# Moving four copies out of PSUM from ScalarE to VectorE in a fused Mamba and FP4 feed-forward kernel

## The chip, the cores and the metric

The kernel runs on the 8 cores of one Trainium2 chip. Each core takes two of the 16 sequences (512 tokens) and all of the weights; the cores exchange nothing. The metric is the device time of the slowest core in microseconds. Before the change its median is 94.48 us over 3 runs (94.43 to 94.72).

## The reference, cut to what matters

For the input x the program computes x + mamba(xn) + ffn(xn), with xn the layer norm of x (width 128).

```
mamba: x_in, z = split(xn @ in_proj.T);  x_in = silu(causal_conv4(x_in) + conv_b)
       delta, B, C = split(x_in @ x_proj.T);  dt = softplus(delta @ dt_proj.T + b)
       h[t] = exp(dt[t] * A) * h[t-1] + dt[t] * B[t] * x_in[t]     (256 channels x 16 states)
       y[t] = sum_s h[t,s] * C[t,s] + D * x_in[t];   out = (y * silu(z)) @ out_proj.T
ffn:   q(v) = v in blocks of 16, scaled by max|v|/6 and rounded to the FP4 grid, scaled back
       h = silu(q(xn) @ q(w_gate).T) * (q(xn) @ q(w_up).T);   out = q(h) @ q(w_down).T
```

The hidden width of the feed-forward part is 352. Everything is float32.

## The kernel before, in words

All five engines have their program written out by hand as one straight list of instructions, and semaphores alone tie them together. What stands earlier in an engine's list runs earlier on it; there is no planner.

The recurrence is worked in 8 steps n = 0 to 7 (2 halves of the channels, 4 groups of 4 states). For every step ScalarE computes four exponentials into PSUM (`expo`, L330), VectorE runs four scans of 512 tokens over them (`scan`, L554), TensorE turns the states (`turn_states`, L717), ScalarE copies them out (`move_turned`, L337) and TensorE sums them against the diagonal C (`sum_states`, L742). The products of u and B that the scans add are made by GpSimd for steps 1 to 7 (`times_b`, L687, two instructions of 128x1024 a step) from rows of B that SP's queue spreads over the partitions (L284). For step 0 VectorE makes them itself from PSUM (`first_dbx`, L543).

The feed-forward part is threaded through these steps. Weights and xn are quantised early by VectorE and GpSimd. TensorE turns the quantised weights of w_down into the bank `y_ps[1]` (`turn_down`, L825) and the quantised x into `y_ps[0]` (L748). In step 0, behind the fourth exponential and the second softplus (L391), ScalarE's `move_down_xq` copies both out: three copies of 128 columns into `downT` (L400), which raise `moved_ffn` to 3, and one of 512 columns into `xqT` (L403), which raises `moved["xqT"]`. Then `silus` loads the SiLU table, works the two halves of z (L410), the four tiles of the gate (L413), and loads the table of the exponential again.

TensorE begins step 0's feed-forward products when both semaphores are up:

```
pe.wait_ge(moved["xqT"], 1)
ffn_in_proj("gate", 0, gate_bank(0), gateT, moved_ffn, 3)
ffn_in_proj("gate", 3, gate_bank(3), gateT, moved["z"], 2)
ffn_in_proj("up", 0, up_bank(0), upT, moved["z"], 1)
```

The first gate product writes `y_ps[1]`, the bank of the turned w_down. The fourth gate product needs the bank of the second z half. Four gate and four up products follow one another (L754 in the trace, a helper's line), and behind them in TensorE's list stand the first transposes of the states. VectorE, behind its fourth scan, waits for each up product, multiplies it with the gate (`times_up`, L561), and then goes on with the scans of step 1. Between the scans of step 1 it takes the largest of the hidden state's blocks (L585), and behind them their small scale (L221), in step 2 the reciprocal (L222) and its factor (L223), on which GpSimd waits for the quotients (L225) ahead of its products for step 4. Most of these small operations are helpers, so that one line serves the weights, x and the hidden state.

Of the kernel before, what the change touches and what calls it, by code (L numbers as in the profile page):

```python
# [21 lines left out]
P = 128  # L22
# [16 lines left out]
HCHUNKS = [(0, 128), (128, 128), (256, 96)]  # L39
# [11 lines left out]
def mamba_ffn_program(nc, x, in_proj_w, conv_w, conv_b, x_proj_w, dt_proj_w, dt_proj_b, A_log, D,  # L51
# [11 lines left out]
    with ExitStack() as ctx:  # L63
        def sb(name, shape, dt=F32):
            return ctx.enter_context(nc.sbuf_tensor(name, shape, dt))

        def bank(name):
            return ctx.enter_context(nc.psum_tensor(name, [P, 512], F32))

        def sem(name):  # L70
            return ctx.enter_context(nc.semaphore(name))


        y_ps = [bank(f"y_ps{h}") for h in range(HALVES)]
# [28 lines left out]
        downT = sb("downT", [P, 3, P])  # L103
# [11 lines left out]
        xqT = sb("xqT", [P, TOK])  # L115
# [43 lines left out]
        turned_ffn = sem("turned_ffn")  # L159
# [6 lines left out]
        moved_ffn = sem("moved_ffn")  # L166
# [11 lines left out]
        made = {k: sem(f"made_{k}") for k in ("xnT", "x", "bc", "delta", "xqT", "z", "gate", "up", "hq", "y", "out")}  # L178
        moved = {k: sem(f"moved_{k}") for k in ("xnT", "bc", "xqT", "z", "gate", "hq")}
# [31 lines left out]
        def seqs(ap):  # L211
            return ap.rearrange("p (b t) -> p b t", b=SEQS)
# [101 lines left out]
        def _(act):  # L314
# [4 lines left out]
            def expo(n, j):  # L319

                half, s, m = n // NSG, SG * (n % NSG) + j, SG * n + j
                if m == 0:
                    act.wait_ge(a_ready, 1)
                    act.wait_ge(dA_zeroed, 1)
                if n % NSG == 0 and j == 0:
                    act.wait_ge(dt_done, half + 1)
                if m >= 2:
                    act.wait_ge(scan_done, m - 1)
                cols = lambda t: seqs(t)[:, :, 1:SEQ]
                act.activation(cols(dA_ps[j % 2][:, :]), cols(dt[:, half, :]), ACT.Exp,  # L330
                               scale=A_col[:, half, s:s + 1]).then_inc(exp_done, 1)

            def move_turned(n, q):
                act.wait_ge(turned, 4 * n + q + 1)
                if q == 0 and n >= 2:
                    act.wait_ge(summed, n - 1)
                act.copy(hT[:, n % 2, 4 * q:4 * q + 4, :].rearrange("p o d -> p (o d)"),  # L337
                         turn_ps[q % 2][:, :]).then_inc(hT_moved, 1)
# [12 lines left out]
            for k in range(TAPS):  # L351
# [4 lines left out]
                last = act.activation(tap_nat[:, k, :], in_nat[:, 0, :], ACT.Copy, scale=conv_col[:, 0, k:k + 1])  # L356
# [15 lines left out]
            for d in range(HALVES):  # L372
                last = act.activation(D_diag[:, d, :], ident[:, :], ACT.Copy, scale=D_col[:, d:d + 1])
# [14 lines left out]
            def softplus_1():  # L388
                act.preload_act_table_set("softplus")
                act.wait_ge(made["delta"], 2)  # L390
                act.activation(dt[:, 1, :], misc_ps[0][:, :], ACT.Softplus, bias=dtb_col[:, 1:2]).then_inc(dt_done, 1)  # L391

            def move_gate_up(m):
                act.wait_ge(turned_ffn, m + 1)
                act.copy((gateT, upT)[m][:, :], turn_ps[1 - m][:, 0:HID]).then_inc(moved_ffn, 1)

            def move_down_xq():
                act.wait_ge(turned_ffn, 3)
                for c, (_, n) in enumerate(HCHUNKS):
                    last = act.copy(downT[0:n, c, :], y_ps[1][0:n, c * P:c * P + P])  # L400
                last.then_inc(moved_ffn, 1)
                act.wait_ge(made["xqT"], 1)
                act.copy(xqT[:, :], y_ps[0][:, :]).then_inc(moved["xqT"], 1)  # L403

            def silus():

                act.preload_act_table_set("silu_and_others")
                for i, e in enumerate((1, 0)):
                    act.wait_ge(made["z"], i + 1)
                    act.activation(silu_z[:, e, :], misc_ps[e][:, :], ACT.Silu).then_inc(moved["z"], 1)  # L410
                for t in range(TILES):
                    act.wait_ge(made["gate"], t + 1)
                    act.activation(hid[:, t, :], gate_bank(t)[:, 0:HID], ACT.Silu).then_inc(moved["gate"], 1)  # L413
                act.preload_act_table_set("natural_log_exp_and_others")

            def move_hq(c):
                w = HCHUNKS[c][1]
                act.wait_ge(made["hq"], c + 1)
                act.copy(hqT[0:w, c, :], hq_bank(c)[0:w, :]).then_inc(moved["hq"], 1)

            def move_yT(half):
                act.wait_ge(summed, (NSG, STEPS - 1)[half])
                if half:
                    act.wait_ge(made["y"], 1)
                act.copy(yT[:, :], y_ps[half][:, :]).then_inc(yT_moved, 1)

            for n in range(STEPS):
                expo(n, 0)
                expo(n, 1)
                if n == 0:  # L430
                    move_gate_up(0)
                    move_gate_up(1)
                else:
                    move_turned(n - 1, 0)
                    move_turned(n - 1, 1)
                if n == 5:
                    move_yT(0)
                if n == 6:
                    move_hq(2)
                expo(n, 2)  # L440
                if n == 7:
                    move_turned(n - 1, 2)
                    move_turned(n - 1, 3)
                expo(n, 3)
                if n == 0:
                    softplus_1()
                    move_down_xq()
                    silus()
                elif n < 7:
                    move_turned(n - 1, 2)  # L450
                    move_turned(n - 1, 3)
                if n == 5:
                    move_hq(0)
                    move_hq(1)
# [4 lines left out]
        def _(dve):  # L459
# [66 lines left out]
            for q in range(2):  # L526
                last = dve.memset(seqs(dA_ps[q][:, :])[:, :, 0:1], 0.0)
# [17 lines left out]
            def scan(n, j):  # L545
# [6 lines left out]
                if j == 0 and n >= 3:  # L552
# [2 lines left out]
                                       data1=dbx[n % 3][:, j, :], initial=0.0, op0=ALU.mult, op1=ALU.add  # L555
                                       ).then_inc(scan_done, 1)

            def times_up(t):
                dve.wait_ge(made["up"], t + 1)
                dve.wait_ge(moved["gate"], t + 1)  # L560
                dve.tensor_tensor(hid[:, t, :], hid[:, t, :], up_bank(t)[:, 0:HID], ALU.mult).then_inc(hid_done, 1)  # L561
# [27 lines left out]
            for n in range(STEPS):  # L589
                for j in range(SG):  # L590
                    if n == 0 and j % 2 == 0:
                        first_dbx(j)
                        first_dbx(j + 1)
                    scan(n, j)
                    if n == 5 and j == 3:
                        gate_0()
                    if n == 7 and j == 1:

                        times_c(0)
                        times_c(1)  # L600
                        dve.wait_ge(multiplied, 2)
                        dve.tensor_tensor(prod[:, 0, :], prod[:, 0, :], prod[:, 1, :], ALU.add).then_inc(multiplied, 1)
                    if n == 1 and j % 2 == 1:
                        largest_hid(j // 2)
                    if n == 2 and j == 1:
                        dve.wait_ge(qh_v, 3)
                        small_rcp(dve, qh_scale).then_inc(qh_v, 1)
                        dve.wait_ge(qh_v, 4)
                        small_shrink(dve, qh_scale).then_inc(qh_v, 1)
                    if n == 2 and j == 3:  # L610
                        dve.wait_ge(dt_done, 2)
                        dve.tensor_tensor(u[:, 1, :], dt[:, 1, :], x_in[:, 1, :], ALU.mult).then_inc(u_done[1], 1)
                    if n == 3 and j == 1:
                        dve.wait_ge(qh_p, 1)
                        exponent(dve, *H_[2:]).then_inc(qh_v, 1)
                    if n == 3 and j == 3:
                        dve.wait_ge(qh_v, 6)
                        step_up(dve, *H_[2:]).then_inc(qh_v, 1)
                    if n == 4 and j == 3:
                        dve.wait_ge(qh_v, 7)  # L620
                        step_off(dve, *H_[2:]).then_inc(qh_v, 1)
                if n == 0:
                    for t in range(TILES):
                        times_up(t)
                if n == 1:
                    dve.wait_ge(qh_v, 2)
                    small_scale(dve, qh_scale).then_inc(qh_v, 1)
# [334 lines left out]
```

## Time and profile before

| | |
|---|---|
| median of 3 runs | 94.48 us (94.43 to 94.72) |
| the profiled execution's own time | 94.14 us |
| its longest span (core 6) | 92.3 us; the cores lie between 90.0 and 92.3 |
| busy time of PE / DVE / ACT / POOL on core 6 | 71.9 / 73.3 / 59.9 / 57.5 us |
| DVE's share of the span | 79% |
| DMA | 9.56 MB, mean 104 GB/s |

The profile is that of the slowest core; the other cores were profiled in the same execution. PE is TensorE, DVE VectorE, ACT ScalarE, POOL GpSimd, SP the queue of SyncE. An instruction counts as busy from its start to its end, also while it is held up inside. The idle time in front of an instruction is put down to the engine or transfer whose semaphore came last.

### The profile page before, as it was taken

The numbers are of one execution on the slowest core, as the hardware profiler recorded it, in microseconds if no ns is written. First come the engines' busy times: TensorE is split into PE (matmuls) and PEld (weight loads), VectorE is DVE, ScalarE is ACT, GpSimd is POOL, SyncE is SP. The second block draws the span as 40 slices with busy tenths as digits, with TensorE's granted clock in tenths as the row PEclk, the third lists the DMA queues.
The fourth block names the chain that finished last, engine by engine and source line by source line (L and its number), as shares of the span: only waits on it lengthen the run. The fifth ranks groups of instructions, "written<-read, shape, count | busy, mean of one in ns | idle before, by whom it ended". The sixth has DMA issues, their size and how long they took to land.

```text
span 92.3 us, 1503 instructions; the slowest of 8 cores (90.0 to 92.3 us)
## 1 busy us (share of the span) xinstructions
PE 71.9 (78%) x569; PEld 49.1 (53%) x569; DVE 73.3 (79%) x98; ACT 59.9 (65%) x105; POOL 57.5 (62%) x36
## 2 busy tenths in 40 slices
PE   3952999999599998987297089697595897998370
PEld 2220975532234534665285077586493896985260
DVE  0078274997978780499999999999999989999960
ACT  5012552979914999998755757687978999772000
POOL 6600017309799894992970879999589999930000
PEclk9999999999999999999759755799999999999999
DMA  1979910000018799868970000049000000000004
GB/s 36 274 183 248 408 75 0 0 0 0 0 28 232 236 176 344 209 181 277 312 300 32 0 7 0 0 105 346 11 0 0 0 0 0 7 0 0 0 0 114
DMA packets 6258, 9.56 MB, mean 104 GB/s; under 512 B 1510, under 2 KB 4556, under 8 KB 6124
## 3 DMA queue, kind: packets, MB, share of 16 engines
q1 hardware_dynamic: 5980, 9.22, 33.0%
q10 hardware_dynamic: 272, 0.26, 0.9%
q8 instruction: 4, 0.07, 0.3%
q14 instruction: 2, 0.02, 0.1%
HBM read 8.07 MB, written 1.41 MB: 103 GB/s over the span
## 4 chain that ended last, share of the span: by engine, by line
POOL 32%; DMA 17%; PE 14%; issue 13%; DVE 9%; ACT 5%; SPq 5%; POOLq 3%; DVEq 0%
POOL dbx L687 27%; DMA b_rows<-bc_rows_dram 8%; DMA conv_col<-in_L_attn_conv_w 8%; PE misc_ps L754 5%; DVE dbx L570 4%; DVE hs L554 4%; PE dA_ps L770 3%; POOL fp_quotients L235 3%; POOL fp_quotients L225 3%; POOLq L63 3%; PE misc_ps L877 2%; SPq L295 2%; DMA bc_rows_dram<-bc_rows 2%; PE y_ps L748 1%; ACT L380 1%
## 5 line engine op out<-in xcount | busy, mean ns | idle before, releaser
L687 POOL TENSOR_TENSOR dbx<-u,b_rows 128x1024 f32<-128x1024 f32 x14 | 34.9, 2522 | 3.9 <-DMA b_rows<-bc_rows_dram 3.3
L554 DVE TENSOR_TENSOR_SCAN hs<-dA_ps,dbx 128x512 f32<-128x512 f32 x32 | 37.0, 1203 | 0.5 <-ACT dA_ps L330 0.3
L717 PE MATMUL turn_ps<-ident,hs 128*128 128x128 f32 x112 | 18.5, 316 | 9.5 <-DVE hs L554 9.1
L330 ACT ACTIVATE dA_ps<-dt,A_col 128x510 f32<-128x510 f32 x32 | 21.7, 693 | 4.7 <-DVE hs L554 4.6
L717 PEld LDWEIGHTS turn_ps<-ident,hs 128*128 128x128 f32 x112 | 15.6, 200 | 12.4 <-DVE hs L554 10.5
L337 ACT COPY hT<-turn_ps 128x512 f32<-128x512 f32 x28 | 15.3, 588 | 3.5 <-PE turn_ps L717 3.4
L742 PE MATMUL y_ps<-hT,c_diag 128*32 128x128 f32 x224 | 8.9, 311 | 0.0
L225 POOL TENSOR_TENSOR fp_quotients<-fp_values,ffn_scale 128x1120 f32<-128x1120 f32 x1 | 2.1, 2096 | 9.8 <-DVE ffn_scale L223 9.8
L742 PEld LDWEIGHTS y_ps<-hT,c_diag 128*32 128x32 f32 x224 | 7.0, 148 | 1.4 <-issue 0.5
L760 PE MATMUL misc_ps<-ident 128*128 128x512 f32 x4 | 3.8, 1101 | 1.5 <-POOL ident L648 1.5
L463 DVE BATCH_NORM_STATS2 stats<-x_sb 128x6 f32<-128x128 f32 x4 | 0.9, 281 | 4.9 <-DMA x_sb<-in_L_attn_x 4.9
L225 POOL TENSOR_TENSOR fp_quotients<-fp_values,qh_scale 128x1408 f32<-128x1408 f32 x1 | 2.6, 2588 | 3.2 <-DVE qh_scale L223 3.2
L561 DVE TENSOR_TENSOR fp_values<-fp_values,misc_ps 128x352 f32<-128x352 f32 x3 | 1.6, 521 | 3.8 <-PE misc_ps L754 3.6
L570 DVE TENSOR_TENSOR dbx<-hs,b_rows 128x512 f32<-128x512 f32 x4 | 4.1, 1056 | 0.0
L754 PE MATMUL misc_ps<-xnT,inT 128*128 128x512 f32 x6 | 3.7, 704 | 0.0
L229 POOL TENSOR_TENSOR qx<-qx,qx_step 128x512 f32<-128x512 f32 x1 | 2.3, 2277 | 2.3 <-DVE qx_step L228 2.3
L754 PE MATMUL misc_ps<-xnT,convT 128*128 128x512 f32 x8 | 3.6, 592 | 0.0
L235 POOL TENSOR_TENSOR fp_quotients<-fp_quotients,qh_scale 128x1408 f32<-128x1408 f32 x1 | 2.6, 2593 | 1.6 <-DVE fp_quotients L233 1.6
L770 PE MATMUL dA_ps<-dtwT,xp_nat 128*128 128x256 f32 x8 | 3.4, 571 | 0.0
L872 PE MATMUL misc_ps<-downT,hqT 128*128 128x128 f32 (+1 forms) x24 | 3.0, 274 | 0.0
L342 ACT ACTIVATE rstd<-meanvar 128x4 f32<-128x4 f32 x1 | 0.2, 206 | 4.2 <-DVE meanvar L466 4.2
L224 DVE TENSOR_REDUCE ffn_scale<-fp_values 128x70 f32<-128x1120 f32 x1 | 1.3, 1319 | 2.0 <-DMA fp_values<-in_L_ffn_w_down 2.0
(148 smaller groups left out, 130.8 us busy)
## 6 DMA issues: line engine op xcount, KB each, us to landing
b_rows<-bc_rows_dram SPq DMA_DIRECT2D x10, 512.0 KB, 6.8
c_diag_dram<-c_diag SPq DMA_DIRECT2D x1, 1024.0 KB, 6.4
c_diag<-c_diag_dram SPq DMA_DIRECT2D x2, 512.0 KB, 10.0
x_sb<-in_L_attn_x SPq DMA_DIRECT2D x1, 256.0 KB, 4.1
dtw_nat<-in_L_attn_dt_proj_w ACTq DMA_DIRECT2D x1, 256.0 KB, 3.8
xp_nat<-in_L_attn_x_proj_w SPq DMA_DIRECT2D x1, 256.0 KB, 5.1
in_nat<-in_L_attn_in_proj_w SPq DMA_DIRECT2D x1, 256.0 KB, 5.2
out<-x_sb SPq DMA_DIRECT2D x2, 128.0 KB, 1.9
```

The costliest lines, as they stand in the source:

```text
L225: by_rcp = lambda eng, sc, src, q: eng.tensor_tensor(blk(q), blk(src), wide(sc, 2), ALU.mult)
L235: by_scale = lambda eng, sc, q: eng.tensor_tensor(blk(q), blk(q), wide(sc, 1), ALU.mult)
L330: act.activation(cols(dA_ps[j % 2][:, :]), cols(dt[:, half, :]), ACT.Exp, scale=A_col[:, half, s:s + 1]).then_inc(exp_done, 1)
L337: act.copy(hT[:, n % 2, 4 * q:4 * q + 4, :].rearrange("p o d -> p (o d)"), turn_ps[q % 2][:, :]).then_inc(hT_moved, 1)
L554: dve.tensor_tensor_scan(out=hs[n % 3][:, TOK * j:TOK * j + TOK], data0=dA_ps[j % 2][:, :], data1=dbx[n % 3][:, j, :], initial=0.0, op0=AL ...
L570: dve.tensor_tensor(prod[:, j, :], hs[(STEPS - 1) % 3][:, TOK * j:TOK * j + TOK], c_rows[:, j, :], ALU.mult).then_inc(multiplied, 1)
L687: pool.tensor_tensor(dbx[n % 3][:, 2 * p:2 * p + 2, :], u[:, half, :].unsqueeze(1).broadcast_to([P, 2, TOK]), b_rows[:, SG * sg + 2 * p:SG ...
L717: last = pe.transpose(turn_ps[q % 2][:, o * P:o * P + P], cols[:, 4 * q + o, :], ident[:, :])
L742: last = pe.matmul(y, lhsT=by_off(c_diag[:, sg, :])[:, off, :], rhs=hT[:, n % 2, off, :], start=False, stop=(n in (NSG - 1, STEPS - 2) and ...
L754: last = pe.matmul(ps, lhsT=l, rhs=r, start=(k == 0), stop=(k == len(lhs) - 1))
L760: pe.matmul(misc_ps[0][:, :], lhsT=ident[:, :], rhs=ident[:, :].unsqueeze(1).broadcast_to([P, TILES, P]), start=True, stop=True)
L770: return pe.matmul(dA_ps[0][:, DI * kb:DI * kb + DI], lhsT=xp_nat[:, c, kb * P:kb * P + P], rhs=dtwT[:, c, :], start=(c == 0), stop=(c == 1))
```

## The change

`move_down_xq` is taken out of ScalarE's list and put into VectorE's: behind the fourth scan of step 0 and ahead of its waits for the up products. On VectorE the copy of the turned x comes first and the three copies of w_down behind it. The semaphores that they raise are the same, and no other engine's list is touched.

```diff
--- before.py
+++ after.py
@@ -394,14 +394,6 @@
                 act.wait_ge(turned_ffn, m + 1)
                 act.copy((gateT, upT)[m][:, :], turn_ps[1 - m][:, 0:HID]).then_inc(moved_ffn, 1)
 
-            def move_down_xq():
-                act.wait_ge(turned_ffn, 3)
-                for c, (_, n) in enumerate(HCHUNKS):
-                    last = act.copy(downT[0:n, c, :], y_ps[1][0:n, c * P:c * P + P])
-                last.then_inc(moved_ffn, 1)
-                act.wait_ge(made["xqT"], 1)
-                act.copy(xqT[:, :], y_ps[0][:, :]).then_inc(moved["xqT"], 1)
-
             def silus():
 
                 act.preload_act_table_set("silu_and_others")
@@ -444,7 +436,6 @@
                 expo(n, 3)
                 if n == 0:
                     softplus_1()
-                    move_down_xq()
                     silus()
                 elif n < 7:
                     move_turned(n - 1, 2)
@@ -554,6 +545,14 @@
                 dve.tensor_tensor_scan(out=hs[n % 3][:, TOK * j:TOK * j + TOK], data0=dA_ps[j % 2][:, :],
                                        data1=dbx[n % 3][:, j, :], initial=0.0, op0=ALU.mult, op1=ALU.add
                                        ).then_inc(scan_done, 1)
+
+            def move_down_xq():
+                dve.wait_ge(made["xqT"], 1)
+                dve.tensor_copy(xqT[:, :], y_ps[0][:, :]).then_inc(moved["xqT"], 1)
+                dve.wait_ge(turned_ffn, 3)
+                for c, (_, n) in enumerate(HCHUNKS):
+                    last = dve.tensor_copy(downT[0:n, c, :], y_ps[1][0:n, c * P:c * P + P])
+                last.then_inc(moved_ffn, 1)
 
             def times_up(t):
                 dve.wait_ge(made["up"], t + 1)
@@ -620,6 +619,7 @@
                         dve.wait_ge(qh_v, 7)
                         step_off(dve, *H_[2:]).then_inc(qh_v, 1)
                 if n == 0:
+                    move_down_xq()
                     for t in range(TILES):
                         times_up(t)
                 if n == 1:
```

## Rows read from the trace of the kernel before

**Rows 1.** Cores: span from first to last instruction, mean granted clock.
```profile
core 4: 92.0 us, clock 0.943
...
core 6: 92.3 us, clock 0.945
```

**Rows 2.** Busy time by stretch on core 6: length, then each engine.
```profile
38.00:77.00 39.00, 29.54 (x357) 24.65 (x356) 38.25 (x38) 31.24 (x54) 31.77 (x14) 0.87 0.30 99
```

**Rows 3.** Timeline, core 6, VectorE: start, duration, instruction, idle before and its releaser.
```profile
31.99 2.33 DVE L554 TENSOR_TENSOR_SCAN hs<-dA_ps,dbx 128x512 f32<-128x512 f32 x2
37.96 0.52 DVE L561 TENSOR_TENSOR fp_values<-fp_values,misc_ps 128x352 f32<-128x352 f32 x1 [3.64 <-PE misc_ps L754]
...
40.18 2.33 DVE L554 TENSOR_TENSOR_SCAN hs<-dA_ps,dbx 128x512 f32<-128x512 f32 x2
...
46.34 1.60 DVE L221 TENSOR_SCALAR qh_scale<-qh_scale 128x88 f32<-128x88 f32 x1
47.86 2.33 DVE L554 TENSOR_TENSOR_SCAN hs<-dA_ps,dbx 128x512 f32<-128x512 f32 x2
```

**Rows 4.** Timeline, core 6, ScalarE from 30 to 41 us.
```profile
32.96 0.58 ACT L400 COPY downT<-y_ps 128x128 f32<-128x128 f32 x3
33.42 0.60 ACT L403 COPY xqT<-y_ps 128x512 f32<-128x512 f32 x1
...
35.34 1.08 ACT L410 ACTIVATE silu_z<-misc_ps 128x512 f32<-128x512 f32 x2
...
37.37 0.48 ACT L413 ACTIVATE fp_values<-misc_ps 128x352 f32<-128x352 f32 x1
...
39.16 1.30 ACT L330 ACTIVATE dA_ps<-dt,A_col 128x510 f32<-128x510 f32 x2
```

**Rows 5.** Timeline, core 6, TensorE: the gate and up products, two instructions each.
```profile
34.08 0.85 PE L754 MATMUL y_ps<-gateT,xqT 128*128 128x352 f32 x2
...
36.47 0.86 PE L754 MATMUL misc_ps<-gateT,xqT 128*128 128x352 f32 x2 [0.35 <-ACT silu_z L410]
37.17 0.76 PE L754 MATMUL misc_ps<-upT,xqT 128*128 128x352 f32 x2
37.76 0.76 PE L754 MATMUL y_ps<-upT,xqT 128*128 128x352 f32 x2
```

**Rows 6.** VectorE's groups by shape, core 6: count, busy us, mean ns, idle before.
```profile
L543 DVE TENSOR_TENSOR dbx<-u,y_ps 128x512 f32<-128x512 f32 x1 | 0.7, 689 | 0.6 <-PE y_ps L831 0.6
...
L228 DVE TENSOR_SCALAR qx_step<-qx_step 128x512 f32<-128x512 f32 x1 | 0.4, 427 | 0.0
...
L223 DVE TENSOR_SCALAR qh_scale<-qh_scale 128x88 f32<-128x88 f32 x1 | 0.2, 205 | 0.0
```

**Rows 7.** Timeline, core 6, GpSimd.
```profile
30.81 4.67 POOL L687 TENSOR_TENSOR dbx<-u,b_rows 128x1024 f32<-128x1024 f32 x2 [0.26 <-DMA b_rows<-bc_rows_dram]
...
43.20 4.68 POOL L687 TENSOR_TENSOR dbx<-u,b_rows 128x1024 f32<-128x1024 f32 x2 [1.82 <-DMA b_rows<-bc_rows_dram]
51.10 2.59 POOL L225 TENSOR_TENSOR fp_quotients<-fp_values,qh_scale 128x1408 f32<-128x1408 f32 x1 [3.22 <-DVE qh_scale L223]
```

**Rows 8.** Timeline, core 4: VectorE, TensorE, GpSimd at the same places.
```profile
32.87 2.33 DVE L554 TENSOR_TENSOR_SCAN hs<-dA_ps,dbx 128x512 f32<-128x512 f32 x2
...
38.09 0.76 PE L754 MATMUL misc_ps<-upT,xqT 128*128 128x352 f32 x2
...
45.17 2.38 POOL L687 TENSOR_TENSOR dbx<-u,b_rows 128x1024 f32<-128x1024 f32 x1 [0.41 <-DMA b_rows<-bc_rows_dram]
...
47.26 0.35 DVE L221 TENSOR_SCALAR qh_scale<-qh_scale 128x88 f32<-128x88 f32 x1
```

**Rows 9.** Timeline, core 0: VectorE's L221 of the hidden state.
```profile
45.21 2.30 DVE L221 TENSOR_SCALAR qh_scale<-qh_scale 128x88 f32<-128x88 f32 x1
```

**Rows 10.** Timeline, core 6: a GpSimd product and a VectorE instruction beside it.
```profile
13.55 2.10 POOL L225 TENSOR_TENSOR fp_quotients<-fp_values,ffn_scale 128x1120 f32<-128x1120 f32 x1 [9.76 <-DVE ffn_scale L223]
...
15.05 0.75 DVE L509 TENSOR_SCALAR conv_x<-misc_ps,conv_col 128x512 f32<-128x512 f32 x1 [1.59 <-PE misc_ps L754]
```

## The prediction

> **What bounds the kernel now.** I read four views in this order. First the spans of the cores: in the profiled execution core 6 is last with 92.3 us and core 4 has 92.0 [rows 1]. The execution's own time is 94.14 us, so 1.84 us lie around the longest span; the median of the other runs is 94.48, 0.34 above it. I make the sum against 94.14 and add its difference to 94.48.
>
> Second the busy time by stretch: from 38 to 77 us VectorE is busy 38.25 of 39.00 us [rows 2]. Behind the gate and up products VectorE is the bound: what makes it begin later there moves the end, unless a wait counted as busy takes the delay up.
>
> Third the stretch around the change. VectorE ends its fourth scan at 31.99 + 2.33 = 34.32 and is idle 3.64 us until the first up product (37.96) [rows 3]. So the copies look free there. But ScalarE, before the change, has made them by 33.42 + 0.60 = 34.02 [rows 4], and TensorE starts the first gate product at 34.08 [rows 5]: VectorE comes free after the point at which the copies are already done. ScalarE matters a second time: its SiLUs of z run 35.34 to 36.42, and the fourth gate product, which needs the bank that they free, starts at 36.47 after a pause of 0.35 us [rows 4, 5].
>
> Fourth, the instruction that decides how much of a delay arrives. The small scale of the hidden state's quantisation (L221, 128x88) takes 1.60 us from 46.34 on core 6 [rows 3], while a TENSOR_SCALAR of the same shape (L223) takes 205 ns [rows 6]. It ends at 47.94, and GpSimd's pair of products that runs beside it ends at 43.20 + 4.68 = 47.88 [rows 7]. On core 4 it takes 0.35 us and ends at 47.61, GpSimd's product at 45.17 + 2.38 = 47.55 [rows 8]. Both times 0.06 us behind GpSimd: VectorE is held there until GpSimd's instruction is over. GpSimd's start at 43.20 is set by a transfer of B rows (1.82 us of idle before it [rows 7]), which the change does not touch. So on core 6 the next scan (47.86) starts when GpSimd allows it, and VectorE may come to L221 up to 1.60 - 0.20 = 1.40 us later at no cost. Core 4 has only 0.15 us of such cover. The cover differs from core to core: on core 0 L221 takes 2.30 us [rows 9].
>
> The Trainium skill says why ("SBUF — State Buffer", Who interferes with whom): VectorE shares one port pair with GpSimd, a 2-port VectorE instruction needs it, and whoever comes second blocks for the whole instruction. The trace agrees with the two ends just given.
>
> **The change, part by part.**
>
> *Removed from ScalarE:* three copies of downT (32.96) and one of xqT, to 34.02 [rows 4]: 1.06 us, of which 0.08 overlap with the second softplus, so 0.98. The table load and the z SiLUs come earlier by that: SiLUs end near 36.42 - 0.98 = 35.44. The wait for z before the fourth gate product goes.
>
> *Added to VectorE:* four copies from PSUM, behind the fourth scan. No row shows a VectorE copy from PSUM. Nearest: L543, 512 columns with one operand in PSUM, 0.69 us [rows 6]; L561, 352 columns, 0.52 [rows 3]. That is 0.17 us per 160 columns, so 128 columns cost 0.69 - 0.41 = 0.28. Successive instructions overlap by 0.08 (L221 ends at 47.94, the next scan starts at 47.86 [rows 3]). Sum: 0.61 + 0.20 + 0.20 + 0.28 = 1.29 us. Low end: 0.43 for xqT (L228, 512 columns from SBUF) and 0.205 for each downT piece (L223) [rows 6]: 0.35 + 0.125 + 0.125 + 0.205 = 0.81. High end: L509 reads PSUM in 0.75 us [rows 10], 0.06 more than L543; so 0.75 and 0.34 each with no overlap, 1.77. I take 1.29, since L543 and L561 read PSUM in just this stretch.
>
> The Trainium skill speaks for the slower rate too ("VectorE: DVE Perf Modes", Why PSUM operands drop a tier): fp32 from PSUM moves one element per cycle. An estimate from its 0.96 GHz is 0.53 us of streaming for xqT, against 0.27 at two per cycle; the row of 0.69 fits the first with a fixed part of 0.16, so nearer 1.29 than 0.81.
>
> *What waits.* The copies start at 34.32 - 0.08 = 34.24 and end at 35.53; TensorE follows 0.06 later (as 34.02 to 34.08), at 35.59, 1.51 us later than now. Both semaphores are needed, since the first gate product writes the bank that holds the turned down weights. Behind it in TensorE's order stand all gate and up products, then the transposes of the states. The first product behind a pause takes 0.70 (36.47 to 37.17), each further one 0.59 (37.17 to 37.76) [rows 5]; with no stall for z the first up product starts at 35.59 + 0.70 + 3 x 0.59 = 38.06. Now it is 37.17: the delay is 0.89 us, 0.62 given back. VectorE's four up products and its next scan (now 40.18) move by 0.89, to 41.07.
>
> *ScalarE behind it.* The fourth gate product starts at 37.47 in place of 36.47, so its SiLU goes from 37.37 to about 38.37; 1.79 us later (39.16 - 37.37 [rows 4]) the exponentials begin, at 40.16, the first done at 40.81, before 41.07. Cover 0.26 us; without it the excess would be added. Queues: no DMA is moved. SP is passed by nothing; GpSimd's products up to 47.88 read only scans that are already done.
>
> *What arrives at the end.* Core 6: L221 is reached at 47.23, still ends at 47.94: nothing. Core 4: its fourth scan ends at 32.87 + 2.33 = 35.20, so TensorE starts at 35.20 - 0.08 + 1.29 + 0.06 = 36.47 and the first up product at 38.94 for 38.09 [rows 8]: 0.85 later. L221 is reached at 48.11 and, with GpSimd done, ends at 48.32 in place of 47.61: 0.71 us. Behind it VectorE is as full as on core 6, and GpSimd's quotients (51.10 on core 6, 3.22 us of waiting for VectorE [rows 7]) follow VectorE, so it stays. Core 4's span becomes 92.7 us, and it is the slowest: 92.71 - 92.3 = 0.41 us. Time of this execution 94.55; against the median 94.48 + 0.41, **94.9 us** (+0.4%).
>
> With the low end of the copies (0.49 us less) core 4 ends at 92.2 and core 6 remains slowest: no change. With the high end (0.48 more) core 4 reaches 93.2: +0.9. A gain is excluded by the rows: the start of TensorE may slip 0.62 us for nothing, to 34.70, and the four copies would have to fit in 0.40 us, half of the low end.
>
> **Rivals.**
> 1. *All hidden.* The slowest core is one with cover like core 0 or 6, and none without cover passes it. For it: the spread of L221, and on cores with such cover nothing of the delay is left. Against it: at 0.85 us of shift one core of eight here already passes. Time 94.48.
> 2. *All paid.* In the executions that are timed, the slowest core is one whose GpSimd is done before VectorE reaches L221, as on core 4 but for 0.15 us. Time 94.48 + 0.85 to 0.89, 95.35. Against it: here the last core is a held one.
> 3. *VectorE held at the copies.* If a copy from PSUM were also held behind GpSimd, whose products for step 1 run from 30.81 to 35.48 [rows 7], it would start up to 35.48 - 34.24 = 1.24 us later. With 0.89 that makes 2.13 on core 6, 0.73 past the cover of 1.40, and on core 4 up to 1.24 more than 0.41. Time 95.2 to 96.1. By the same section of "SBUF — State Buffer" in the Trainium skill, an instruction with at most one SBUF operand outside 2-port modes is not held. Against this rival stands L509, which reads PSUM: it ran 15.05 to 15.80 while GpSimd ran 13.55 to 15.65 and took 0.75 us [rows 10]; had it been held it would have ended past 16.2.
> 4. *Faster (the other side).* ScalarE's 0.98 us turn out to be the path: the stall for z goes, the copies on VectorE are done by 34.64, so that the gate products start no later than 34.70. It decides at 0.40 us for the four copies; the most it gives is 0.62 on a core that is not held, 93.9; on core 6 nothing, since L221 waits for GpSimd all the same. The row of 0.43 for one copy of 512 columns alone speaks against it.
>
> **How the numbers follow.** A measurement here tells about 0.3% (0.28 us) from no change. Forecast 0.50 (own range 94.5 to 95.35; a third of it, 0.17, lies within 0.3%, 0.33 above), rival 1 0.25, rival 2 0.15, rival 3 0.04, rival 4 0.06. Faster 0.06, same 0.17 + 0.25 = 0.42, slower 0.33 + 0.15 + 0.04 = 0.52. The range 94.3 to 95.5 takes in rivals 1 and 2 and leaves out 3 and 4 for the most part.
>
> **What would show each step.** On VectorE a group of four copies of about 0.69 and 0.28 us each behind the fourth scan; TensorE's first gate product 1.3 to 1.6 us later than now, with no wait for z before the fourth; idle of VectorE before the first up product about 3.2 us; L221 shorter by some 0.9 us on cores where it was over 1.1, and at 0.2 on the slowest core. The prediction is wrong if the gate products start before 34.7 on core 6, if the exponentials and not the up products hold the first scan of the second group, or if the delay of 0.89 appears whole at the end of a core whose L221 had 1.4 us to give.

## The result, and the profile after

The changed kernel takes 95.15 us (median), the kernel before 94.59 over the same number of runs; the ratio is 1.0056 with a 95% interval of 1.0029 to 1.0084. In time that is 0.53 us more (0.27 to 0.79); 94.9 us, 0.41 more, was forecast. The change makes the kernel slower, by half a per cent. The ratios, here and below, leave out executions that took over 1.5% longer than the fastest of their kernel or showed one die's cores at a lower granted clock: four of the changed kernel's 20 (96.08 to 99.27 us), one of e5's 12 and three of e4's six.

The cores of the profiled execution (span, mean granted clock):

```profile
core 0: 93.4 us, clock 0.945
...
core 4: 92.9 us, clock 0.963
```

Core 0 is last now. VectorE's timeline on it (start, duration, instruction, idle before) answers to [rows 3]:

```profile
33.50 2.33 DVE L545 TENSOR_TENSOR_SCAN hs<-dA_ps,dbx 128x512 f32<-128x512 f32 x2
35.75 0.66 DVE L551 COPY xqT<-y_ps 128x512 f32<-128x512 f32 x1
36.33 0.67 DVE L554 COPY downT<-y_ps 128x128 f32<-128x128 f32 x3
40.38 0.52 DVE L560 TENSOR_TENSOR fp_values<-fp_values,misc_ps 128x352 f32<-128x352 f32 x1 [3.38 <-PE misc_ps L754]
...
42.60 2.33 DVE L545 TENSOR_TENSOR_SCAN hs<-dA_ps,dbx 128x512 f32<-128x512 f32 x2
...
48.76 0.20 DVE L221 TENSOR_SCALAR qh_scale<-qh_scale 128x88 f32<-128x88 f32 x1
48.88 2.33 DVE L545 TENSOR_TENSOR_SCAN hs<-dA_ps,dbx 128x512 f32<-128x512 f32 x2
```

The four copies stand behind the fourth scan and take 35.75 to 37.00, 1.25 us. The idle time that they were to use has hardly gone: 3.38 us in front of the first up product, where there were 3.64. What VectorE waits for moved with the copies. TensorE on the same core, answering to [rows 5]:

```profile
37.15 0.83 PE L754 MATMUL y_ps<-gateT,xqT 128*128 128x352 f32 x2 [1.53 <-DVE downT L554]
...
39.00 0.75 PE L754 MATMUL misc_ps<-gateT,xqT 128*128 128x352 f32 x2
39.59 0.76 PE L754 MATMUL misc_ps<-upT,xqT 128*128 128x352 f32 x2
```

TensorE is idle 1.53 us for the copy of downT. The pause of 0.35 in front of the fourth gate product is gone: no wait stands in that row any more. Counted from the end of the fourth scan (35.83), the first up product starts 3.76 us later; before, on core 6, it was 37.17 - 34.32 = 2.85. So 0.91 us arrive at VectorE. ScalarE, answering to [rows 4], is not the bound:

```profile
35.75 1.09 ACT L402 ACTIVATE silu_z<-misc_ps 128x512 f32<-128x512 f32 x2
...
39.79 0.46 ACT L405 ACTIVATE fp_values<-misc_ps 128x352 f32<-128x352 f32 x1
...
41.57 1.30 ACT L330 ACTIVATE dA_ps<-dt,A_col 128x510 f32<-128x510 f32 x2
```

Two exponentials take 1.30 and the first of them about 0.69 (the mean of one), so it ends at 42.26; the scan starts at 42.60, when the up products are done. Last, L221 and GpSimd. On core 0 L221 takes 0.20 us at 48.76, and GpSimd on it was done at 45.55 + 2.34 = 47.89:

```profile
45.55 2.34 POOL L687 TENSOR_TENSOR dbx<-u,b_rows 128x1024 f32<-128x1024 f32 x1 [0.28 <-DMA b_rows<-bc_rows_dram]
52.12 2.59 POOL L225 TENSOR_TENSOR fp_quotients<-fp_values,qh_scale 128x1408 f32<-128x1408 f32 x1 [4.23 <-DVE qh_scale L223]
```

Only core 4 is still held at L221, for 0.87 us; VectorE's timeline there:

```profile
47.32 0.87 DVE L221 TENSOR_SCALAR qh_scale<-qh_scale 128x88 f32<-128x88 f32 x1
48.12 1.21 DVE L545 TENSOR_TENSOR_SCAN hs<-dA_ps,dbx 128x512 f32<-128x512 f32 x1
```

In the execution before five of the eight cores took between 0.35 and 2.30 us for L221, three 0.20 or 0.21. In this one it is one core held and seven at 0.20 or 0.21. On all eight cores the first up product is multiplied 4.55 or 4.56 us behind the fourth scan; before, it was 3.45 to 3.92.

### The profile page after: what moved, and what is told of

Read it like the earlier page. It is cut to its first block, busy times and chain, and to the rows that moved or that the text cites. A ratio compares the mean times of both kernels' runs of the same rounds, so it can differ in the third digit from the quotient of the medians.

```text
span 93.4 us, 1503 instructions; the slowest of 8 cores (90.6 to 93.4 us)
## 1 busy us (share of the span) xinstructions
PE 71.5 (77%) x569; PEld 49.2 (53%) x569; DVE 73.3 (78%) x102; ACT 59.4 (64%) x101; POOL 57.5 (62%) x36
## 4 chain that ended last, share of the span: by engine, by line
DMA 28%; POOL 25%; PE 13%; issue 11%; DVE 9%; ACT 5%; SPq 3%; POOLq 3%; DVEq 0%
POOL dbx L687 20%; DMA b_rows<-bc_rows_dram 13%; DMA xp_nat<-in_L_attn_x_proj_w 9%; DMA c_diag_dram<-bc_rows 5%; PE misc_ps L754 5%; DVE dbx L569 4%; DVE hs L545 4%; PE dA_ps L770 3%; POOL fp_quotients L235 3%; POOL fp_quotients L225 3%; POOLq L63 2%; PE misc_ps L877 2%; DMA bc_rows_dram<-bc_rows 2%; ACT L380 1%; SPq L284 1%
## 5 line engine op out<-in xcount | busy, mean ns | idle before, releaser
L717 PE MATMUL turn_ps<-ident,hs 128*128 128x128 f32 x112 | 17.6, 305 | 8.8 <-DVE hs L545 8.4
L717 PEld LDWEIGHTS turn_ps<-ident,hs 128*128 128x128 f32 x112 | 14.9, 199 | 11.7 <-DVE hs L545 9.7
L748 PE MATMUL turn_ps<-ident,dtw_nat 128*128 128x128 f32 x4 | 1.1, 431 | 4.0 <-DMA xp_nat<-in_L_attn_x_proj_w 4.0
L748 PEld LDWEIGHTS turn_ps<-ident,dtw_nat 128*128 128x128 f32 x4 | 0.7, 216 | 5.5 <-DMA xp_nat<-in_L_attn_x_proj_w 5.5
L534 DVE TENSOR_TENSOR dbx<-u,turn_ps 128x512 f32<-128x512 f32 x2 | 1.4, 686 | 2.5 <-PE turn_ps L831 2.5
```

The lines of the kernel that those rows point to most:

```text
L717: last = pe.transpose(turn_ps[q % 2][:, o * P:o * P + P], cols[:, 4 * q + o, :], ident[:, :])
```

## The experiments

Theory: what costs is that the gate products start later, as VectorE comes free behind the time at which ScalarE had made the copies; part of the 0.9 us is hidden where GpSimd holds VectorE at L221. Rivals: VectorE's 1.25 us of extra work is the cost by itself; the hold at L221 hides nothing; the copies are free in VectorE's idle time and the loss is something else. Ratios are to the kernel before, with their 95% intervals; differences in us are taken from the ratios unless medians are named.

### The cover taken away: L221 moved, without and with the change

e1 is the kernel before, e2 the changed one, both with this edit:

```diff
                     if n == 2 and j == 1:
+                        dve.wait_ge(qh_v, 2)
+                        small_scale(dve, qh_scale).then_inc(qh_v, 1)
                         dve.wait_ge(qh_v, 3)
                         small_rcp(dve, qh_scale).then_inc(qh_v, 1)
...
-                if n == 1:
-                    dve.wait_ge(qh_v, 2)
-                    small_scale(dve, qh_scale).then_inc(qh_v, 1)
```

Expected of e1: 

> The kernel before, with VectorE's small scale of the hidden state (L221) taken from ahead of step 2's first scan to behind its second. Theory (VectorE is held at L221 until GpSimd's products are done, and that is the cover which swallowed part of the delay): VectorE goes straight on to the scans of step 2, L221 takes 0.2 us on every core, cores like 0 and 6 end 1.2 to 2 us earlier, and the slowest core becomes one that was hardly held: 0.4 to 0.6 us below the kernel before, 94.0. Rival (the hold is only a look of the record, or GpSimd or a transfer holds the next step anyway): the same time as before, 94.5.

Measured: 93.62 us, ratio 0.9879 (0.9841 to 0.9917): 1.15 us faster, 1.02 by the medians. A second time (e7): 93.57 us, 1.12 faster by the medians. On record both runs have one and the same ratio and interval, so the ratio does not count as two.

Expected of e7: 

> e1's kernel once more, on this chip and beside these: the base of the differences in this group. Every theory: the first up product 3.64 us behind the fourth scan, time 93.6 to 93.7.

VectorE in e1, on its last core (core 0):

```profile
46.44 0.86 DVE L585 TENSOR_REDUCE qh_scale<-fp_values 128x44 f32<-128x704 f32 x1
47.22 2.33 DVE L554 TENSOR_TENSOR_SCAN hs<-dA_ps,dbx 128x512 f32<-128x512 f32 x2
49.46 0.18 DVE L221 TENSOR_SCALAR qh_scale<-qh_scale 128x88 f32<-128x88 f32 x1
```

and GpSimd on it:

```profile
45.80 2.37 POOL L686 TENSOR_TENSOR dbx<-u,b_rows 128x1024 f32<-128x1024 f32 x1 [0.24 <-DMA b_rows<-bc_rows_dram]
```

VectorE goes from the second reduction straight to the scan at 47.22, while GpSimd works until 48.17. In the old place L221 would have been held here until about then. The two scans, each with one operand in PSUM and one in SBUF, take 2.33 us beside it, as they do everywhere: they are not held. L221 takes 0.18 us behind GpSimd's end. The rival that the hold is only a look of the record falls. The gain was about twice what I had expected (0.4 to 0.6): the sum had taken one execution, in which a core with hardly any hold stood 0.3 us behind the last one.

Expected of e2: 

> The changed kernel with the same move of L221. Theory: with no cover anywhere the whole delay of the gate products arrives on every core, so this lies 0.85 to 0.89 us above e1, about 94.9, and no more than 0.3 us below the changed kernel, whose slowest core is not held any more. Rival (the delay is taken up somewhere else behind step 1): it lies over e1 by the 0.5 us by which the change lies over the kernel before, or less.

Measured: 94.33 us, ratio 0.9964 (0.9938 to 0.9990). Against e1 that is 0.0085, 0.80 us (0.71 by the medians), near the 0.85 to 0.89 of the theory; the 0.5 of the rival is not excluded by the intervals alone. The stages decide: VectorE on e2's core 2

```profile
32.27 2.33 DVE L545 TENSOR_TENSOR_SCAN hs<-dA_ps,dbx 128x512 f32<-128x512 f32 x2
...
39.15 0.52 DVE L560 TENSOR_TENSOR fp_values<-fp_values,misc_ps 128x352 f32<-128x352 f32 x1 [3.38 <-PE misc_ps L753]
...
49.87 0.70 DVE L222 RECIPROCAL qh_scale<-qh_scale 128x88 f32<-128x88 f32 x1
```

has the first up product 39.15 - 34.60 = 4.55 us behind the fourth scan and the reciprocal 15.27 behind it, and all eight cores show 4.55. In e1 these are 3.45 to 3.71 on the eight cores and, on the core shown, 49.68 - 35.33 = 14.35 (the reciprocal starts at 49.68, the fourth scan ended at 35.33). So 0.9 us arrive at the reciprocal, and behind it nothing gives: from its start to the end of the last scan it is 35.64 to 35.76 us on all eight cores of all ten profiled executions. When a core ends is therefore set by when its fourth scan ends and by how far behind it the reciprocal starts. The first of these alone lies between 33.06 and 35.83 in the one execution of the changed kernel.

The other half of the expectation missed: e2 lies 0.0092 (0.87 us) below the changed kernel, not 0.3 at most. The two profiled executions do not show why. The reciprocal starts 15.26 or 15.27 us behind the fourth scan in e2 and 15.29 or 15.30 on seven cores of the changed kernel; only core 4, with 15.97, was held. I take it that more cores are held in other executions. For it speaks the mean span of all eight cores over the executions that the ratios use, 92.10 us in the changed kernel and 91.79 in e2; no trace shows it.

### The order of the gate products: the start moved, the work left

e3 is the changed kernel with this edit (SiLUs in the same order, the waits of the up products set to it); e5 is e3 with L221 moved as well.

```diff
-                    ffn_in_proj("gate", 0, gate_bank(0), gateT, moved_ffn, 3)
                     ffn_in_proj("gate", 1, gate_bank(1), gateT, dbx_first, 3)
                     ffn_in_proj("gate", 2, gate_bank(2), gateT, dbx_first, 4)
+                    ffn_in_proj("gate", 0, gate_bank(0), gateT, moved_ffn, 3)
```

Expected of e3: 

> The changed kernel with the gate products in the order of tiles 1, 2, 0, 3, the SiLUs of the gate in the same order, so that only the third product, which writes the bank of the turned down weights, waits for the three copies of downT. The copies stay on VectorE. Theory (what costs is the start of the products, not VectorE's work): TensorE starts 0.06 us behind the copy of xqT, 0.6 us earlier than in the changed kernel, first up product only 0.27 us later than in the kernel before; most of that is covered: 94.5 to 94.7. Rival (the 1.25 us of work that VectorE has more is the cost): as the changed kernel, 95.1.

Measured: 94.99 us, ratio 1.0057 (1.0023 to 1.0091): as slow as the changed kernel. By time the theory's number missed. VectorE on core 0, the last:

```profile
32.52 2.33 DVE L545 TENSOR_TENSOR_SCAN hs<-dA_ps,dbx 128x512 f32<-128x512 f32 x2
34.77 0.67 DVE L551 COPY xqT<-y_ps 128x512 f32<-128x512 f32 x1
35.35 0.67 DVE L554 COPY downT<-y_ps 128x128 f32<-128x128 f32 x3
38.75 0.52 DVE L560 TENSOR_TENSOR fp_values<-fp_values,misc_ps 128x352 f32<-128x352 f32 x1 [2.73 <-PE misc_ps L754]
...
47.13 1.34 DVE L221 TENSOR_SCALAR qh_scale<-qh_scale 128x88 f32<-128x88 f32 x1
```

The step itself did what was expected: the first up product comes 38.75 - 34.85 = 3.90 us behind the fourth scan on every core, 0.65 sooner than in the changed kernel. But the last core is held again, 1.34 us at L221, behind GpSimd; five others are held for 0.42 to 2.38 us. GpSimd on core 0:

```profile
43.73 4.68 POOL L687 TENSOR_TENSOR dbx<-u,b_rows 128x1024 f32<-128x1024 f32 x2 [2.28 <-DMA b_rows<-bc_rows_dram]
```

Its start is set by when the rows of B came (2.28 us of waiting), and this can hide what the order gave. That is why e5 takes the hold away.

Expected of e5: 

> e3's order of the gate products together with e2's place of L221: all four copies on VectorE, TensorE starts behind the copy of xqT alone, and no hold is left to hide or to add anything. Theory (what costs is the start of the products): the first up product stands 3.90 us behind the fourth scan, 0.26 more than in the kernel before with L221 moved, 0.65 less than in e2; so 0.26 above that kernel and 0.65 below e2, about 93.9. Rival (the copies' 1.25 us of work on VectorE is the cost, which e3's time would allow): as e2, 94.3 to 94.4.

Measured: 93.98 us, ratio 0.9928 (0.9896 to 0.9961), 0.0049 (0.46 us) above e7 in the same group, 0.0036 below e2. The first up product is 3.89 to 3.93 us behind the fourth scan on all eight cores. The position is the theory's, the time lies between the two claims. The mean span of the eight cores, which depends less on which core happens to be last, is nearer to the theory: over the executions that the ratios use it is 90.94 us in e7, 91.24 in e5 and 91.79 in e2, which ran in the other group. That is 0.30 above e7, where the theory said 0.26, and 0.55 below e2, where it said 0.65.

### One part alone

e8 moves only the copy of xqT to VectorE; e6 only the three of downT, with e5's order. Both have L221 moved. The edit of e6, whose `move_down` holds the three copies on VectorE:

```diff
-                act.wait_ge(turned_ffn, 3)
-                for c, (_, n) in enumerate(HCHUNKS):
-                    last = act.copy(downT[0:n, c, :], y_ps[1][0:n, c * P:c * P + P])
-                last.then_inc(moved_ffn, 1)
                 act.wait_ge(made["xqT"], 1)
                 act.copy(xqT[:, :], y_ps[0][:, :]).then_inc(moved["xqT"], 1)
...
+                    move_down()
                     for t in range(TILES):
                         times_up(t)
```

Expected of e8: 

> Only the copy of xqT goes to VectorE, the three of downT stay on ScalarE; the products in the old order; L221 moved. Theory: TensorE starts behind VectorE's 0.67 us copy, at 34.97 in core 6's times, 0.9 later than before, and gets back 0.62 of it as z is ready: first up product 0.25 to 0.3 us later than in e7, as in e5, 93.9. Rival (each copy on VectorE costs its own time): 0.6 above e7, 94.2.

Measured: 93.78 us, ratio 0.9910 (0.9882 to 0.9938), 0.0031 (0.29 us) above e7. The up product again stands 3.89 or 3.90 behind the scan on all eight cores. e5 and e8 put different work on VectorE (1.25 and 0.67 us) and the same start on TensorE; their times agree within their intervals, and both lie below e2. The mean span of the cores is 91.16 us in e8 and 91.24 in e5. This speaks for the start and against the work.

Expected of e6: 

> Only the three copies of downT go to VectorE, the copy of xqT stays on ScalarE; order of the gate products 1, 2, 0, 3; L221 moved. Theory: ScalarE has xqT done 0.4 us earlier and starts its table load then, TensorE starts the first gate product at about 34.0 (core 6's times), the product that waits for downT comes third, at 35.2, behind the copies' end at 34.9; the z SiLUs end at 36.05 in place of 36.42; so the first up product comes 0.37 us earlier than in the kernel before: 0.3 to 0.4 below the kernel before with L221 moved, 93.2 to 93.4, below both kernels. Rival (copies on VectorE delay what follows, whichever they are): 93.9 or above.

Measured: 93.28 us, ratio 0.9860 (0.9821 to 0.9898), 0.29 us below e7 by the medians: the fastest of all, clear of both kernels and not clear of e7 by the intervals. TensorE on core 4:

```profile
34.05 1.34 PE L756 MATMUL turn_ps<-gateT,xqT 128*128 128x352 f32 x4
35.23 0.76 PE L756 MATMUL y_ps<-gateT,xqT 128*128 128x352 f32 x2
35.95 0.86 PE L756 MATMUL misc_ps<-gateT,xqT 128*128 128x352 f32 x2
36.65 0.75 PE L756 MATMUL misc_ps<-upT,xqT 128*128 128x352 f32 x2
```

and VectorE:

```profile
31.96 2.33 DVE L550 TENSOR_TENSOR_SCAN hs<-dA_ps,dbx 128x512 f32<-128x512 f32 x2
34.20 0.66 DVE L557 COPY downT<-y_ps 128x128 f32<-128x128 f32 x3
37.44 0.52 DVE L563 TENSOR_TENSOR fp_values<-fp_values,misc_ps 128x352 f32<-128x352 f32 x1 [2.58 <-PE misc_ps L756]
```

Here the copies are free indeed: they end at 34.86, and the product that needs them starts at 35.23, when TensorE has done two others. The first up product comes 37.44 - 34.29 = 3.15 us behind the scan, on seven of eight cores 3.10 to 3.22, where e7 has 3.47 to 3.71. On core 0 it is 4.35: there TensorE's z products took 3.43 us, at a granted clock of 0.50 from 32 to 34 us. Not all of the gain reaches the end, as L221 in its new place is held again on three cores, for 0.41 to 1.51 us (in e7 on one, for 0.47). The same kind of work on VectorE gives time or takes it, by what waits for it. e6 differs from e7 in the order too; the order alone, with all copies on ScalarE, was not run.

### The dose doubled

```diff
                 dve.wait_ge(made["xqT"], 1)
+                dve.tensor_copy(conv_x[:, :, :].rearrange("p b t -> p (b t)"), y_ps[0][:, :])
                 dve.tensor_copy(xqT[:, :], y_ps[0][:, :]).then_inc(moved["xqT"], 1)
                 dve.wait_ge(turned_ffn, 3)
+                for c, (_, n) in enumerate(HCHUNKS):
+                    dve.tensor_copy(qx_step[0:n, c * P:c * P + P], y_ps[1][0:n, c * P:c * P + P])
```

Expected of e4: 

> The changed kernel with each of the four copies made a second time into memory that is free there, ahead of the one that counts. VectorE is idle 3.4 us behind them. Theory: the gate products start 1.25 us later still and, as the slowest core has no cover left, all of it arrives: 95.15 + 1.25 = 96.4. Rival (VectorE's idle time makes its copies free and the change's loss is something else): 95.1.

Measured: median of six executions 97.05 us; ratio 1.0170 (1.0102 to 1.0238), which rests on the three shortest of them, 1.6 us above the kernel before and 1.1 above the changed one, for 1.25 expected. The rival that the copies lie in idle time and cost nothing falls. In the profiled execution, the longest of the six, the first up product is 5.74 or 5.75 us behind the fourth scan on cores 1, 3, 4 and 5, 1.19 more than in the changed kernel. On cores 0, 2, 6 and 7 it is 7.16 to 8.72: there TensorE's granted clock fell, which the last section shows. How much of that is in the shorter executions is not known, so the time of e4 alone is no clean measure of the dose; the four undisturbed cores are.

## Why the prediction was right, and where it was not

*What bounds the kernel.* Right: a delay ahead of the up products moves everything behind them, except where VectorE is held at L221. e1 and e2 show both halves of it, and the constant 35.7 us behind the reciprocal shows that nothing later takes the delay up.

*The copies.* 1.29 us expected, 1.25 measured; the one of 512 columns took 0.66 us where L543 had suggested 0.69. The low end of 0.81 and the high one of 1.77 were far off. By the Trainium skill ("VectorE: DVE Perf Modes", Why PSUM operands drop a tier) any PSUM operand holds fp32 to the plain 1× rate; an estimate from that page's 0.96 GHz is 0.40 us for 384 columns. The trace agrees: on core 0 the copy of 512 columns took 662 ns and one of 128 columns 278, 0.38 us for the 384 between them.

*What waits.* TensorE starts 37.15 - 35.83 = 1.32 us behind the fourth scan; 1.27 was worked out. The delay of the first up product is 0.91 for 0.89, and the wait for z went as said. The idle time of VectorE is 3.38 us, where 3.2 was said; the prediction's own sum gives 38.85 - 35.53 = 3.32.

*ScalarE behind it.* 0.34 us of cover for the 0.26 forecast; the exponentials are not late.

*The last core.* Right as a mechanism: the last core of the changed kernel is one that is not held. But it was core 0 and not core 4, and that I could name the delay core by core was an illusion: core 0, which had the longest hold before, has none after, because its fourth scan ended at 35.83 in the one execution and 33.13 in the other. At its start TensorE waited 4.0 us for the transfer of `xp_nat` in the one and 1.4 in the other, and from 28 to 30 us the granted clock was 0.50 in the one and 1.00 in the other. Such things differ from run to run by more than the effect. So the expectation that L221 would be shorter by 0.9 us on each held core can't be read from two executions.

*The size at the end.* The term that was mis-sized is the cover. Of core 4's delay of 0.85 us, 0.14 were to be taken up by its hold and 0.30 by its distance to the last core, leaving 0.41. By the ratios, 0.80 us arrive without holds (e2 against e1) and 0.53 with them, so about 0.27 are swallowed in place of 0.44. The forecast is inside the measured interval of 0.27 to 0.79, but that it came so near is in part luck: the 0.30 belongs to the one execution that was profiled, and another would have given another sum. The rows showed a pile of five held cores, and the hold costs the kernel before 1.0 to 1.15 us (e1); I used it as cover only and did not see it as a cost.

*The rivals.* All hidden: no, the interval excludes 1. All paid (0.85 to 0.89): outside the interval, and shown only where L221 is moved. VectorE held at the copies: no, the copy of xqT starts 0.08 or 0.09 us before the recorded end of the fourth scan on every core and takes 0.66 or 0.67, also on core 1, where GpSimd's products run from 28.49 to 37.79 and the copy stands at 32.97. This is as the Trainium skill has it ("SBUF — State Buffer", Who interferes with whom): a VectorE instruction with at most one SBUF input, outside the 2-port modes, does not contend with GpSimd. Faster: no; but e6 shows that the 0.62 us which ScalarE's copies cost could be had in part, 0.25 to 0.6 us at the first up product, with only downT on VectorE and the product that needs it third.

What stays open: e3's time (1.0057) does not show the 0.65 us that its rows show at the up products. I put it down to the holds, which e5 supports by position and by the mean span of the cores; by the time of the slowest core e5 and e2 alone are not clear of each other. Nor is it shown where the changed kernel loses the 0.87 us that e2 has back.

## What to carry to other kernels

An engine's idle time is worth something only from the moment at which it begins: compare the end of the work ahead of the gap with the time at which the moved result is needed, not the length of the gap with the work. Move the part whose reader can come later (downT, behind two other products), and leave the part that starts the chain (xqT) with the engine that is free first. And look for instructions that take several times the duration of their own shape: here one of them (L221) hid a wait for GpSimd, and moving it gave about twice what the change cost.

## What was not expected

The first is the size of the hold. A VectorE instruction of 0.2 us standing beside GpSimd's products cost 1.0 to 1.15 us of a kernel of 94.6, and an edit of five lines gave it back.

The second is in e4. Busy time by stretch on core 2 (length, PE, PEld, DVE, ACT, POOL, granted clock, DMA):

```profile
34.00:36.00 2.00, 1.06 (x2) 0.23 (x2) 2.00 (x4) 1.99 (x3) 2.00 (x2) 1.00 1.07 242
...
38.00:40.00 2.00, 2.00 (x4) 1.13 (x4) 0.00 (x0) 0.46 (x1) 1.63 (x1) 0.50 0.93 174
```

and its TensorE rows:

```profile
37.65 1.51 PE L757 MATMUL y_ps<-gateT,xqT 128*128 128x352 f32 x2 [2.59 <-DVE downT L557]
38.95 2.55 PE L757 MATMUL turn_ps<-gateT,xqT 128*128 128x352 f32 x4
```

Behind a pause of 2.59 us the granted clock is 0.50, the lower of its two levels (1.2 GHz), and two gate products take 2.55 us in place of 1.35. Cores 0, 6 and 7 show the same; on cores 1, 3, 4 and 5 the clock stayed at 1.00 behind pauses of 2.59 to 2.77. This was one execution, the longest of that kernel's six, and it was not tried whether the pause is the cause. A pause of that length is not needed, at any rate: on core 4 of the kernel before it was 0.50 from 28 to 30 us, though TensorE had worked since 24.17 behind an idle time of 0.93. In the changed kernel, with pauses up to 1.59 us, all eight cores ran the gate products at full rate. Had the clock fallen there, the loss could have been larger than anything in the prediction, which had not weighed it: on core 2 of e4 the first up product came 2.98 us later than on the undisturbed cores.
